# A two-layer decoder on one core: first stacks in halves, cross-attention tiles in the tail of self-attention, row maxima sent from ScalarE's queue, spikes counted by levels

**Trace summary.** The page is one execution under the profiler, slowest core; times in us unless marked ns, Lnnn a source line. Parts: engine busy times, 40 slices in busy tenths (PEclk is TensorE's granted clock), DMA queues, the critical chain, the costliest instruction groups (busy, mean ns, idle before and its releaser), DMA issues.

```text
span 978.8 us, 10547 instructions
## 1 busy us (share of the span) xinstructions
PE 596.1 (61%) x3604; PEld 307.4 (31%) x3604; DVE 592.1 (60%) x1233; ACT 441.1 (45%) x796; POOL 224.4 (23%) x317
## 2 busy tenths in 40 slices
PE   3496888787474887865523323333745674549993
PEld 1012222222112565533412212212422432427652
DVE  1495869798007675318887897784623535953543
ACT  2024777777373565442315436423325361024653
POOL 4100240101004343033322333212000000550111
PEclk8557989899686798877855555555579897659997
DMA  5922404000503100000004000100222000000000
GB/s 112 242 35 33 67 1 67 1 3 17 64 7 51 14 2 1 1 1 0 1 7 13 1 0 1 21 11 11 24 34 29 9 1 0 1 1 1 1 22 22
DMA packets 25141, 22.74 MB, mean 23 GB/s; under 512 B 8944, under 2 KB 24312, under 8 KB 24832
## 3 DMA queue, kind: packets, MB, share of 16 engines
q1 hardware_dynamic: 24224, 21.28, 13.3%
q10 hardware_dynamic: 864, 0.79, 0.6%
HBM read 7.08 MB, written 1.05 MB: 8 GB/s over the span
## 4 chain that ended last, share of the span: by engine, by line
PE 37%; DVE 30%; ACT 11%; issue 8%; DMA 5%; POOL 4%; SPq 4%; ACTq 1%; DVEq 0%; POOLq 0%
PE ps L539 28%; PE ps L546 5%; DVE max_t L1184 4%; SPq L436 3%; ACT x_t L869 3%; DMA arena<-parts 3%; PE ps L654 3%; DMA q_st<-max_p 2%; ACT arena L939 2%; DVE ln_st L1146 2%; DVE arena L1442 1%; DVE arena L1288 1%; DVE arena L1459 1%; DVE q_st L1461 1%; DVE arena L1228 1%
## 5 line engine op out<-in xcount | busy, mean ns | idle before, releaser
L1184 DVE TENSOR_REDUCE max_t<-ps 128x1 f32<-128x512 f32 x256 | 159.4, 681 | 60.1 <-PE ps L539 58.5
L539 PE MATMUL ps<-arena,q_st 48*128 48x512 bf16 (+2 forms) x768 | 131.5, 301 | 81.0 <-DMA arena<-parts 34.1
L939 ACT ACTIVATE arena<-ps 128x1024 f32<-128x1024 f32 x128 | 125.8, 1023 | 59.2 <-PE ps L539 58.5
L539 PE MATMUL ps<-arena,v_aug 128*32 128x512 f32 (+1 forms) x768 | 111.0, 652 | 11.2 <-ACT o_f L1003 10.3
L539 PE MATMUL ps<-q_st,arena 51*128 51x512 bf16 (+1 forms) x320 | 102.2, 421 | 20.2 <-DMA q_st<-max_p 17.5
L539 PEld LDWEIGHTS ps<-arena,q_st 48*128 48x128 bf16 (+1 forms) x768 | 48.4, 109 | 184.4 <-DVE max_t L1184 90.9
L539 PE MATMUL ps<-mats,arena 128*128 128x128 f32 x544 | 77.4, 296 | 14.2 <-POOL arena L1654 12.4
L1563 POOL TENSOR_TENSOR ln_rs<-ln_mv,consts 128x4 f32<-128x4 f32 x32 | 7.6, 239 | 312.2 <-DVE ln_mv L1149 312.2
L539 PEld LDWEIGHTS ps<-mats,arena 128*128 128x128 f32 x544 | 70.0, 205 | 24.6 <-DVE arena L1247 12.6
L546 PE MATMUL ps<-mats,x_t 128*128 128x128 f32 x80 | 20.4, 404 | 86.5 <-ACT x_t L869 86.5
L869 ACT ACTIVATE x_t<-ln_in,ln_rs 128x128 f32<-128x128 f32 x96 | 39.5, 485 | 36.4 <-POOL ln_rs L1566 36.4
(11 more groups left out here) (216 smaller groups left out, 1120.3 us busy)
## 6 DMA issues: line engine op xcount, KB each, us to landing
q_st<-parts SPq DMA_DIRECT2D x48, 128.0 KB
q_st<-parts SPq DMA_DIRECT2D x48, 64.0 KB
mats<-in_mats SPq DMA_DIRECT2D x1, 2688.0 KB, 17.8
arena<-parts SPq DMA_DIRECT2D x36, 64.0 KB
x_t<-in_x_t SPq DMA_DIRECT2D x1, 1024.0 KB
out_x<-x_t SPq DMA_DIRECT2D x16, 64.0 KB, 1.7
rows<-in_rows SPq DMA_DIRECT2D x1, 960.0 KB
arena<-parts SPq DMA_DIRECT2D x48, 19.2 KB
```

What stands on the lines that cost most here:

```text
L539: return nc.tensor.matmul(out, lhs, rhs, start=start, stop=stop, **k)
L939: nc.scalar.activation(e_buf[:, r % 4, j:j + 2, :], ps[:, j:j + 2, :], ACT.Exp, scale=SCALE)\
L1184: nc.vector.tensor_reduce(max_t[:, u % 2, t, at:at + 1], ps[:, banks[0], :], AX_X, ALU.max, negate=True).then_inc(S["a_max"], 1)
```

**Starting point.**

| what | value |
|---|---|
| time, median of 3 runs | 978.36 us (977.34 to 981.97) |
| profiled execution: time, span | 980.62 us, 978.8 us |
| mean granted TensorE clock | 0.749 of full speed |
| TensorE busy | 596.1 us (61%) |
| VectorE busy | 592.1 us (60%) |
| ScalarE busy | 441.1 us (45%) |
| GpSimd busy | 224.4 us (23%) |

**Task.**

```python
# self-attention
q, k, v = heads(x @ w_Q), heads(x @ w_K), heads(x @ w_V)
probs = softmax(einsum('bhtd,bhsd->bhts', q, k) / sqrt(8))
x = layernorm(x + merge(einsum('bhts,bhsd->bhtd', probs, v)))
# cross-attention
scores = einsum('bhqd,bhkd->bhqk', heads(x @ wq), heads(ctx @ wk)) / sqrt(8) + mask
x = layernorm(x + merge(softmax(scores) @ heads(ctx @ wv)) @ wo)
# FFN: a spiking neuron over five steps
y = square(relu(x @ W_fc.T)) @ W_proj.T
def step(mem, _):
    mem_new = 0.9 * mem + y - (mem - 1 > 0)
    return mem_new, (mem_new - 1 > 0)
x = layernorm(x + sum_of_spikes / 5)
```

**Patch.**

- First stacks: new weight columns `q00` and `k00` put the heads of batch 0 in two halves; each transfer of batch 0's stacks is cut in two, the first half of the heads first, and the Q transfers of a part go out when that part is made. Inputs beyond the first ones are issued after both halves have landed.
- Row maxima: the two transfers of a unit are issued by ScalarE's queue after its copy, not by SyncE's.
- Cross-attention: K's stack gets a buffer of its own (`kc_st`), in another layout with fewer, larger transfers; projections come at steps 58, 68, 84 and 114 and not 100, 104, 108 and 116. The four tiles of batch 0 are scored at steps 116 to 125 of self-attention, and the loop of `cross_attention` is four steps shorter.
- FFN: five levels of y, found on the host from the step function alone, replace the simulated steps. VectorE reads y from PSUM; ScalarE's copy of y is gone.
- The compiler is given `dynamic_dma_scratch_size=2048`.

```diff
-EARLY = (100, 104, 108, 116)
+EARLY = (58, 68, 84, 114)
+K_STACK = {4: 0, 5: 1, 6: 2}
+AHEAD_OF_CROSS = (116, 119, 122, 125)
...
+                if k in AHEAD_OF_CROSS:
+                    yield ("s", AHEAD_OF_CROSS.index(k))
+                if k - 2 in AHEAD_OF_CROSS:
+                    yield ("p", AHEAD_OF_CROSS.index(k - 2))
...
-            for k in range(NT + 11):
+            for k in range(NT + 7):
...
-                for kind, lag in (("pt", 5), ("s", 0), ("p", 1), ("pv", 6), ("norm", 7)):
-                    if 0 <= k - lag < NT:
+                for kind, lag in (("pt", 1), ("s", -4), ("p", -3), ("pv", 2), ("norm", 3)):
+                    first = TB if kind in "sp" else 0
+                    if first <= k - lag < NT:
                         yield (kind, (k - lag) // TB, (k - lag) % TB)
-                for kind, lag in (("at", 8), ("wo", 9), ("ln_b", 12)):
+                for kind, lag in (("at", 4), ("wo", 5), ("ln_b", 8)):
...
+        def first_stack(engine, t, h, j, src, part_of):
+
+            for s in range(SLOTS):
+                if part_of[s] == j:
+                    for e in range(2):
+                        to, at = 64 * e + s * HD, 64 * e + 32 * h
+                        engine.dma_start(t[to:to + HD, 0, UNIT * h:UNIT * h + UNIT, :], src[at:at + 32, j, :])\
+                              .then_inc(S["stack_rest" if h else "stack_dma0"], 16)
...
-            sp.wait_ge(S["q_lo"], 1)
-            stacks(q4, 0, parts[:, 0], Q_PART)
+            for h in range(2):
+                for j, part in enumerate(("hi", "mid", "lo")):
+                    sp.wait_ge(S["q_" + part], 1)
+                    first_stack(sp, q4, h, j, parts[:, 0], Q_PART)
+            sp.wait_ge(S["stack_dma0"], 16 * 4 * SLOTS)
+            sp.wait_ge(S["stack_rest"], 16 * 4 * SLOTS)
             sp.dma_start(x_t[:, :, :], d["x_t"]).then_inc(S["load_s"], 16)
...
+            def cross_keys(third):
+
+                for s in range(2 * third, 2 * third + 2):
+                    for e in range(2):
+                        at, columns = 64 * e + s * HD, 2 * CTX * e
+                        sp.dma_start(kc_st[at:at + HD, :, :, :],
+                                     parts[:, 0, K_PART[s], columns:columns + 2 * CTX]).then_inc(S["x_dma0"], 16)
...
-                elif kind == "cross" and i < 3:
+                elif kind == "cross" and 0 < i < 3:
                     sp.wait_ge(S["x_lo"], i + 1)
-                    sp.wait_ge(S["st"], (NB - 1) * NH * 2)
...
+                    sp.wait_ge(S["st"], 2 * NH * 2)
+                    cross_stack(i, q_st, i - 1, SEQ, Q_PART, 0)
                 elif kind == "max":
-                    b, h0 = unit(i)
-                    sp.wait_ge(S["m_cp"], i + 1)
-                    for e in range(2):
-                        at = 64 * e + STACK
-                        sp.dma_start(q4[at:at + 3, b, h0:h0 + UNIT, :], max_p[3 * UNIT * e:3 * UNIT * e + 3 * UNIT, i % 2, :])\
-                          .then_inc(S[f"m_dma{i}"], 16)
+                    if i in K_STACK:
+                        sp.wait_ge(S["x_lo"], 1)
+                        cross_keys(K_STACK[i])
...
                     nc.scalar.copy(max_p[:, i % 2, :], ps[0:3 * HALF, banks[0], :].bitcast(BF16)[:, 0:SEQ])\
                         .then_inc(S["m_cp"], 1)
+                    b, h0 = unit(i)
+                    act.wait_ge(S["m_cp"], i + 1)
+                    for e in range(2):
+                        at = 64 * e + STACK
+                        act.dma_start(q4[at:at + 3, b, h0:h0 + UNIT, :], max_p[3 * UNIT * e:3 * UNIT * e + 3 * UNIT, i % 2, :])\
+                           .then_inc(S[f"m_dma{i}"], 16)
...
-                    nc.scalar.copy(fy[:, (b - 1) % 2, :], ps[:, 3 + (b - 1) % 2, :]).then_inc(S["f_y"], 1)
...
-                    nc.vector.tensor_scalar(fs[:, 0, :], y, TH, None, ALU.is_gt)
-                    after(stt(fs[:, 1, :], y, SP_[0], y, ALU.mult, ALU.add))
-                    after(stt(fs[:, 2, :], y, TH, fs[:, 1, :], ALU.is_gt, ALU.subtract))
-                    acc, m, t_ = 0, 2, 1
-                    for k in range(3):
-                        new_acc, u_ = 3 + k % 2, 1
-                        stt(fs[:, new_acc, :], fs[:, m, :], -TH, fs[:, acc, :], ALU.is_lt, ALU.add)
-                        after(stt(fs[:, 1, :], fs[:, m, :], SP_[0], y, ALU.mult, ALU.subtract))
-                        new_m = 5 if m == 2 else 2
-                        after(stt(fs[:, new_m, :], fs[:, m, :], -TH, fs[:, 1, :], ALU.is_lt, ALU.add))
-                        acc, m = new_acc, new_m
-                    after(stt(fs[:, 0, :], fs[:, m, :], -TH, fs[:, acc, :], ALU.is_lt, ALU.add))
+                    y = ps[:, 3 + c % 2, :]
+                    dve.wait_ge(S["f_yraw"], c + 1)
+                    after(nc.vector.tensor_scalar(fs[:, 0, :], y, LEVELS[0], None, ALU.is_gt))
+                    for k in range(1, 5):
+                        step = stt(fs[:, k % 2, :], y, LEVELS[k], fs[:, (k - 1) % 2, :], ALU.is_gt, ALU.add)
+                        if k == 4:
+                            step.then_inc(S["f_y"], 1)
+                            dve.wait_ge(S["f_y"], c + 1)
+                        else:
+                            after(step)
...
-    nc = bacc.Bacc("TRN2", target_bir_lowering=False, num_devices=1)
+    nc = bacc.Bacc("TRN2", target_bir_lowering=False, num_devices=1, dynamic_dma_scratch_size=2048)
```

More of the change, by code:

```diff
@@ L27, with spikes, spike_levels @@
 MAGIC = 1.5 * 2.0 ** 23
+def spikes(y):
+    y, mem, count = np.float32(y), np.float32(0), 0
+    for _ in range(5):
+        reset = np.float32(mem - np.float32(1) > 0)
+        mem = (np.float32(0.9) * mem + y) - reset
+        count += int(mem - np.float32(1) > 0)
+    return count
+def spike_levels():
+    out = []
+    for n in range(5):
+        lo, hi = 0, int(np.array([4.0], np.float32).view(np.uint32)[0])
+        while hi - lo > 1:
+            mid = (lo + hi) // 2
+            if spikes(np.array([mid], np.uint32).view(np.float32)[0]) > n:
+                hi = mid
+            else:
+                lo = mid
+        out.append(float(np.array([lo], np.uint32).view(np.float32)[0]))
+    return out
+LEVELS = spike_levels()
 PENALTY = -1e30
@@ L102, in transformer @@
         max_p = sb("max_p", [3 * HALF, 2, SEQ], BF16)
+        kc_st = sb("kc_st", [P, NH, 2, CTX], BF16)
+        x_mx = sb("x_mx", [P, 2, NH])
         w_q = sb("w_q", [P, 4, P], BF16)
@@ L170, in half @@
             return t[64 * e:64 * e + rows_, b, hp, lo:hi]
[L171 to L183, removed]
+        ZW = TB * NH * CTX
+        zs = [arena[:, at:at + ZW].rearrange("p (t h k) -> p t h k", t=TB, h=NH) for at in (8192, 0)]
+        pt_b = [arena[0:CTX, at + ZW:at + ZW + 4 * SEQ].rearrange("p (h q) -> p h q", h=4) for at in (0, 8192)]
+        a_f = arena[:, 15360:15360 + SEQ]
+        w_sizes = arena[:, 15872:15872 + 4 * P]
         rp = d_t[:, 0:3 * TB, :].rearrange("p (i t) c -> p i (t c)", i=3)
@@ L193, in transformer @@
         fh = arena[:, 1024:1024 + 2 * FC * SEQ].rearrange("p (u f q) -> p u f q", u=2, f=FC)
-        fy = arena[:, 5120:5120 + 1024].rearrange("p (u q) -> p u q", u=2)
-        fs = arena[:, 6144:6144 + 6 * 512].rearrange("p (i q) -> p i q", i=6)
+        fs = arena[:, 5120:5120 + 2 * 512].rearrange("p (i q) -> p i q", i=2)
         r0 = q_st[:, :, :, :].rearrange("p u h q -> p (u h q)").bitcast(F32)
@@ L238, in self_attention @@
             for kind, i, banks in with_banks(self_steps(), {"a": 1, "max": 1, "norm": 1, "ln_b": 1, "proj": 3,
-                                                                  "cross": 2}):
+                                                                  "cross": 2, "s": 3}):
                 yield kind, i, ([0, 1, 2], [3, 6, 7])[i] if kind == "proj" and i < 2 else banks
@@ L427, in _ @@
             sp.dma_start(mats[:, 0:3, :], d["mats"][:, 0:3, :]).then_inc(S["load_x"], 16)
+            sp.dma_start(mats[:, 3:5, :], d["mats"][:, 3:5, :]).then_inc(S["load_x1"], 16)
             sp.dma_start(x_f[:, 1:NB, :], d["x_f"][:, 1:NB, :]).then_inc(S["load_x1"], 16)
@@ L452, in _ @@
             sp.dma_start(rows[:, :, :], d["rows"].partition_broadcast(P)).then_inc(S["load_s"], 16)
-            sp.dma_start(mats[:, 3:len(MATS) - 1, :], d["mats"][:, 3:len(MATS) - 1, :]).then_inc(S["load_w"], 16)
+            sp.dma_start(mats[:, 5:len(MATS) - 1, :], d["mats"][:, 5:len(MATS) - 1, :]).then_inc(S["load_w"], 16)
             def cross_stack(n, t, b, width, part_of, columns):
@@ L565, in cross_project @@
                     pe.wait_ge(S["load_s"], 16 * N_SMALL)
-                    mm(take(banks[0], ("x_res", 1))[:, 0:NCTX], mat("xk"), ctx_f[:, :]).then_inc(S["x_raw"], 1)
+                    by_parity = ctx_f[:, :].rearrange("p (u e k) -> p e u k", u=2, e=2)
+                    mm(take(banks[0], ("x_res", 1))[:, 0:NCTX], mat("xk"), by_parity).then_inc(S["x_raw"], 1)
                     cross_v(0, banks[1])
```

(80 more changed lines are left out.)

27 lines of the change are left out of this document (6 added, 21 removed).

**Estimate beforehand.** The prediction saw four stretches standing still: start, row maxima, cross-attention's fill and spike counts. 15 + 3 + 13 - 6 + 9 + 19 = 53 us, so 978 - 53 = 925 us, range 905 to 944.

**After the run.**

| kernel | median | runs |
|---|---|---|
| before | 979.89 us | 4 (977.34 to 981.97) |
| changed | 929.23 us | 4 (926.87 to 930.83) |

A forecast was written before the change was run, and what follows sets the result against it.

The forecast's parts named there:

- Spikes: In the FFN, VectorE's spike counts fall from 13.64 us to about 6 each; then matmuls limit; 19 us back.
- Start: First score waits 18.51 us on a stack transfer; needing half the stacks, it begins near 23, not 38.3: 15 us.
- Stack of batch 1: At the start, batch 1's stack, waited for 8.61 us, is issued sooner too; 3 us more counted.
- Last unit's maxima: Before the last unit all engines stand 13.91 us for a transfer in SyncE's queue; ScalarE's queue saves 13 us.
- Price of 6 us for issuing and early projections: 6 us charged for ScalarE issuing sixteen transfers, mostly in idle time, and for cross projections pulled into the dense stage.
- Tiles in the tail: Four of sixteen cross-attention score tiles move into self-attention's tail; the 16 us fill goes, tail grows by 7: 9 us.
- Other side: ScalarE's sixteen issues stall every unit's exponentials by 5 us and more, delayed loads hold projections: 985 us; slower chance 0.02.

**Why the prediction was right.**

The forecast was 925 us, and 929.23 was measured. The largest single cause is the spike count: with the simulated steps put back alone the kernel took 953.56 us, 23.1 us more by the ratios (the interval of this difference is some 5.4 us to either side) and 19.8 us by the FFN's stretch in the trace, some 40% of the 50.7 us. The rest was there too: 14.4 us at the start, 14.0 at the last unit and 4.6 around the tiles by the traces, with 2.0 us lost in between. Four terms were mis-sized (start, stack of batch 1, price, tiles), and one had its cause only half right. That their errors nearly cancel is luck, so the sum came closer than its terms.

- **Spikes, 19 us forecast.** The step was: four counts stand nearly back to back on VectorE, five comparisons halve them, then the matmuls limit. That held, and so nearly did the size. The FFN (the feed-forward block, from the last statistics of cross-attention on) shrank from 67.8 to 45.7 us, 22.1 us; with the simulated steps alone put back it took 65.5. The four counts with their statistics took 13.6, 11.4, 10.6 and 10.6 us (thirteen operations each, not twelve, and the 13.64 that the forecast named was the longest) and take 6.4, 5.6, 5.6 and 5.6. The third batch starts sooner, since its matmuls stand in TensorE's program behind the transposes of the first batch's normalised rows, for which TensorE waited 12.13 us before and 3.14 now. With 12.5 us of idle time in the stretch instead of 30.7, TensorE was granted 0.96 of its clock and not 0.77 (means of the two levels, 1.2 and 2.4 GHz). So the matmuls limit only in part. The clock alone does not explain the gain: in five further kernels that keep the comparisons the stretch took 45.5 to 49.8 us, at clocks of 0.84 to 0.96; with simulated steps it was 65.5 and 67.8 us at 0.79 and 0.77.
- **Start, 15 us forecast.** This term was too big. The first score did come at 24.25 us, as forecast (near 23), but the step "the first score near 23: 15 us" took one score for the stream of scores. ScalarE issued 24 transfers from 12 to 30 us; V's copies stood behind them in its program and held a PSUM bank, so scores ran only from 32.24, and the first maxima were copied 7.3 us sooner. With the second halves issued after the copies, scores ran from 24.28 without a stop; the kernel took 924.38 us, a gain within the interval, and its trace had lost the lead by the end of cross-attention. With whole stacks and the inputs held back, sustained scores began at 32.88 against about 38.4 before. So by the traces 5.5 of the 6.1 us by which the stream of scores moved came without the halves; the inputs that now wait are the likely cause, which no run undid alone.
- **Stack of batch 1, 3 us forecast.** Too small: the whole wait of 8.61 us went, and between the first and the second unit's maxima the lead grew by 7.1 us. It went because SyncE no longer has to wait for the first maxima before issuing this stack: with the maxima issued by SyncE again it came 17.6 us later (55.07 and not 37.5), TensorE waited 5.26 us, and the kernel took 936.07 us, 7.9 us more by the ratios and 4 to 5 us by the traces. So the queue accounts for 4.0 of the 7.1 us, and what made the rest was not tried. The two errors at the start cancel in part: 18 us forecast, 14.4 found.
- **Last unit's maxima, 13 us forecast through ScalarE's queue.** The wait went, and 14.0 us with it. But in the changed kernel either of two parts is enough to keep it away: with the maxima back on SyncE and the projections early the weight load waited 0.84 us, with the projections late and the maxima on ScalarE 1.66 us. (K's stack went out in half as many transfers in both; whether that would do by itself was not tried.) The forecast named only the queue. With the projections early, what the queue still brings is the earlier stack of batch 1.
- **Price of 6 us for issuing and early projections.** Between the second and the seventh unit's maxima 10 us of lead was lost (-14.4 to -4.4; 217.43 before, 213.05 after, for the seventh) and given back before the eighth, where the late projections used to stand: 253.11 against 238.45, -14.7. Net about none. The loss is the projections', not the issues': with the projections late again and the maxima still issued by ScalarE, the seventh unit's maxima were copied at 203.48, 14.0 us ahead of the kernel before, as much as at the second unit (14.2).
- **Tiles in the tail, 9 us forecast.** Too big, by about half: put back alone, they cost 4.9 us by the ratios (933.38 us, with an interval of some 5 us to either side) and 4.7 us in the tail and fill of the traces. The tail of self-attention took 10.9 us of the 15.5 that the fill of cross-attention lost, where the forecast had 7 of 16.
- **Other side.** The feared stall of 5 us a unit did not come: a pair of issues took ScalarE about 1.5 us, and by the eighth unit's maxima nothing of its cost or of the early projections' is left.

The Trainium skill (DMA: Bandwidth & Descriptors, section Issuing engines are not separate DMA queues) says that transfers run on the same 16 DMA engines whoever issues them, so that a second issuing engine saves only issue time. The traces agree: from ScalarE's queue, amid the stack of batch 1, the first maxima let the second scores begin 3.67 us after the pair was issued (55.03 to 58.70); from SyncE's queue, ahead of that stack, it was 1.65 us (55.02 to 56.67). The gain lay in what SyncE's program could do meanwhile. The same section of the Trainium skill calls the issue time usually small beside the transfer; here it was not: 24 issues took 18.06 us, and half of the stacks had landed 12.3 us after the first of them (11.98 to 24.25).

What stays open: a difference between two of these kernels is known to 5 to 6.5 us to either side. The gain of the tiles (4.9 us) rests on the traces, and that of copying first (5.0 us) is not shown. The inputs that wait, the new layout of K's stack and the compiler's `dynamic_dma_scratch_size` were not undone by themselves.

**What to carry to other kernels.**

A transfer costs the engine that issues it a place in its program: look at what stands behind a run of issues (here V's copies) and at what stands behind a wait in a queue (here the next stack) before counting on an earlier landing. Count the stream and not its first item: when the first consumer starts sooner, ask which buffer stops the third. And where simulated steps depend on one value alone, a few comparisons with levels found beforehand can replace the chain, which pays most where that chain stands back to back (here 20 to 23 us).

**What the hardware showed that was not expected.**

- Issuing a first stack cost by the transfer, not by its size: 24 transfers of 32 rows took ScalarE 18.06 us, 12 of 64 rows 8.86 us, 0.75 and 0.74 us each.
- Stack transfers land slowly even alone: with whole stacks the last was issued at 20.63 us and the whole had landed at 32.8, though no input had been issued since 3.0 us. Before the change the inputs seemed to be the cause of that wait; without them the first score came only 5.5 us sooner.
- The granted clock differs between executions in a stretch whose work is the same: cross-attention from the first transposes to the last statistics took 108.2 us at 0.86 in the changed kernel's profile and 112.0 us at 0.80 in that of the kernel in which ScalarE copies V before it issues the second halves.
